# Linear attention: cumulative sum of the gates on 64x64 tiles, state read and update with 64 stationary columns

## The diff under test

The cumulative sum takes each half of the 128 tokens (a chunk) and each half of the head's 128 features by itself: a stationary of 64 rows and 64 columns times a 64x64 triangle, four such matmuls a head in place of one of 128x128. The chunks' results go to different PSUM banks, so a bank now holds one chunk of eight heads, where it held two chunks of four heads; the two exponentials read it in that order and write as before. The update and the read of the state cut their 128 stationary columns in two parts of 64 in place of four of 32.

```diff
+CB = 64
@@ cumsum
                 for h in range(H):
-                    last = nc.tensor.matmul(bank[:, 2 + h // HH, (h % HH) * P:(h % HH + 1) * P],
-                                            gS[:, h * DK:(h + 1) * DK], tril, start=True, stop=True)
+                    for c in range(2):
+                        tok = slice(c * CH, (c + 1) * CH)
+                        for d in range(0, DK, CB):
+                            last = nc.tensor.matmul(bank[d:d + CB, 2 + c, h * CH:(h + 1) * CH],
+                                                    gS[tok, h * DK + d:h * DK + d + CB], tril[tok, tok],
+                                                    start=True, stop=True)
@@ read_state
                 for h in range(H):
-                    for i in range(P // PB):
-                        tok = slice(i * PB, (i + 1) * PB)
+                    for c in range(2):
+                        tok = slice(c * CH, (c + 1) * CH)
                         last = nc.tensor.matmul(bank[tok, 7, h * DV:(h + 1) * DV], qS[:, h, tok],
-                                                eS[:, h, i * PB // CH, :], start=True, stop=True)
+                                                eS[:, h, c, :], start=True, stop=True)
@@ add_keys
                 for h in range(H):
-                    for i in range(P // PB):
-                        d = slice(i * PB, (i + 1) * PB)
+                    for i in range(DK // CB):
+                        d = slice(i * CB, (i + 1) * CB)
                         last = nc.tensor.matmul(bank[d, 6, h * 2 * DV:(h + 1) * 2 * DV], kkT[:, h, d],
                                                 vbd[:, h, :, :].rearrange("p c e -> p (c e)"), start=True, stop=True)
@@ ScalarE, each pass
-                cum = bank[:, 2:4, :].rearrange("p a (h t) -> p (a h) t", t=P)
-                nc.scalar.activation(eN, cum, ACT.Exp, scale=-1.0).then_inc(sems["en_in"], 1)
+                cum = bank[:, 2:4, :].rearrange("p c (h t) -> p h c t", t=CH)
+                nc.scalar.activation(eN.rearrange("p h (c t) -> p h c t", t=CH), cum, ACT.Exp, scale=-1.0).then_inc(sems["en_in"], 1)
...
-                nc.scalar.activation(eB, cum, ACT.Exp).then_inc(sems["eb_in"], 1)
+                nc.scalar.activation(eB.rearrange("p h (c t) -> p h c t", t=CH), cum, ACT.Exp).then_inc(sems["eb_in"], 1)
```

## The program it belongs to

```python
H, DK, DV, CH, SC = 8, 128, 32, 64, 16
gk = log_sigmoid(x @ Wgk1 @ Wgk2 + bgk2) / 16        # per token, head and DK feature
def step(S, inp):                                     # one chunk of 64 tokens
    bq, bk, bv, bg = inp
    Bc = jnp.cumsum(bg, axis=1)
    Blast = Bc[:, -1]
    q_exp = bq * jnp.exp(Blast)[:, None]
    k_exp = bk * jnp.exp(Blast[:, None] - Bc)
    S_new = jnp.exp(Blast)[..., None] * S + jnp.einsum('bchd,bche->bhde', k_exp, bv)
    O_inter = jnp.einsum('bchd,bhde->bche', q_exp, S_new)
    # ... and within sub-chunks of 16 tokens the masked sum of
    # (q * exp(Bc)) . (k * exp(-Bc)), times v
```

## The kernel as it stood

| | before |
|---|---|
| median of two launches | 402.73 us (401.25 to 404.21) |
| profiled execution, its own time | 402.66 us |
| its span, first to last instruction | 400.9 us |
| mean granted TensorE clock | 0.944 |
| TensorE matmul busy | 324.1 us (81%) |
| VectorE busy | 270.9 us (68%) |
| ScalarE busy | 197.3 us (49%) |
| GpSimd busy | 36.2 us (9%) |

### One profiled run, no edit

How to read it: one execution, slowest core, us unless ns; L and a number is a source line. 1 busy time by engine, 2 the same in 40 slices (tenths; PEclk the granted TensorE clock), 3 DMA queues, 4 the chain that set the end, 5 groups by cost and what they waited for, 6 DMA issues and landing times.

```text
span 400.9 us, 8349 instructions
## 1 busy us (share of the span) xinstructions
PE 324.1 (81%) x3386; PEld 208.2 (52%) x3386; DVE 270.9 (68%) x667; ACT 197.3 (49%) x330; POOL 36.2 (9%) x52
## 2 busy tenths in 40 slices
PE   1899999988999989676979667568676776779797
PEld 1386977867797788424544435344223232334444
DVE  6844768768676975788774948966763655667673
ACT  1448665747456464451363586845331330644360
POOL 3000310101011010100003344200000000000000
PEclk9999999999999999996999898986987887999999
DMA  7950000000000000000000000000000000000002
GB/s 236 319 205 2 2 4 0 3 2 2 3 2 3 2 2 3 2 2 0 0 2 0 2 1 2 2 4 0 2 0 2 2 0 4 1 0 2 26 2 79
DMA packets 7341, 9.26 MB, mean 23 GB/s; under 512 B 1300, under 2 KB 6164, under 8 KB 7304
## 3 DMA queue, kind: packets, MB, share of 16 engines
q1 hardware_dynamic: 7304, 8.74, 6.7%
HBM read 7.59 MB, written 1.05 MB: 22 GB/s over the span
## 4 chain that ended last, share of the span: by engine, by line
PE 50%; DVE 32%; ACT 11%; issue 5%; DMA 1%; SPq 0%; POOL 0%; DVEq 0%; ACTq 0%; POOLq 0%
PE bank L375 11%; DVE nmx L1276 7%; PE bank L498 6%; PE bank L510 5%; PE bank L615 5%; PE bank L626 3%; PE bank L466 3%; DVE scratch L1177 2%; DVE region L1185 2%; PE bank L602 2%; PE bank L367 2%; PE bank L400 2%; DVE st L951 2%; PE bank L545 2%; PE bank L578 2%
## 5 line engine op out<-in xcount | busy, mean ns | idle before, releaser
L903 ACT ACTIVATE scratch<-bank 128x1024 f32<-128x1024 f32 x32 | 31.7, 1025 | 55.6 <-PE bank L602 55.5
L1276 DVE TENSOR_REDUCE nmx<-bank 128x2 f32<-128x512 f32 x64 | 40.1, 680 | 19.8 <-PE bank L578 19.7
L498 PE MATMUL bank<-xnT,W 128*128 128x512 f16 (+1 forms) x192 | 43.4, 379 | 2.0 <-DVE scratch L1177 1.9
L578 PE MATMUL bank<-region 96*128 96x256 bf16 x128 | 24.2, 294 | 19.7 <-DVE nmx L1276 16.7
L375 PE MATMUL bank<-xnT,Wq 128*128 128x128 f32 x256 | 32.4, 280 | 4.5 <-DVE scratch L1127 4.5
L375 PE MATMUL bank<-xnT,Wk 128*128 128x128 f32 x256 | 32.7, 283 | 1.3 <-ACT scratch L801 1.2
L375 PEld LDWEIGHTS bank<-xnT,Wq 128*128 128x128 f32 x256 | 29.9, 192 | 7.4 <-DVE scratch L1127 7.0
L375 PEld LDWEIGHTS bank<-xnT,Wk 128*128 128x128 f32 x256 | 31.1, 198 | 4.6 <-ACT scratch L801 3.8
L498 PEld LDWEIGHTS bank<-xnT,W 128*128 128x128 f16 (+1 forms) x192 | 18.3, 100 | 25.8 <-issue 7.7
L510 PE MATMUL bank<-W,region 128*128 128x256 f16 x192 | 26.6, 287 | 5.6 <-DVE region L1185 5.4
L578 PEld LDWEIGHTS bank<-region 96*128 96x128 bf16 x128 | 10.2, 102 | 38.8 <-DVE nmx L1276 30.6
(11 more groups left out here) (154 smaller groups left out, 604.2 us busy)
## 6 DMA issues: line engine op xcount, KB each, us to landing
Wk<-in_wk SPq DMA_DIRECT2D x1, 1024.0 KB, 7.1
Wq<-in_wq SPq DMA_DIRECT2D x1, 1024.0 KB, 7.2
out<-Xe SPq DMA_DIRECT2D x8, 128.0 KB, 1.7
region<-in_w1t SPq DMA_DIRECT2D x1, 704.0 KB, 8.6
region<-in_w2t SPq DMA_DIRECT2D x1, 704.0 KB, 9.5
region<-in_w3t SPq DMA_DIRECT2D x1, 640.0 KB, 9.8
Xe<-in_x SPq DMA_DIRECT2D x4, 128.0 KB, 2.4
Xe<-in_x SPq DMA_DIRECT2D x1, 512.0 KB, 4.1
```

The lines of the kernel that those rows point to most:

```text
L498: last = nc.tensor.matmul(bank[0:r, up_bank(g) + j, :], w[:, k, m * P:m * P + r], xp[:, k, c * HT:(c + 1) * HT], start=(k == 0 and part == ...
L578: last = nc.tensor.matmul(bank[:, a % 2, h2 * T:(h2 + 1) * T], qkT[0:SK, 2 * g + h2, k0 + qt * P:k0 + (qt + 1) * P], qkT[0:SK, QH + g, k0: ...
L903: nc.scalar.activation(prob[:, u % SLOTS, :, :].rearrange("p k n -> p (k n)"), bank[:, b0:b0 + 2, :].rearrange("p a n -> p (a n)"), ACT.Ex ...
L1276: nc.vector.tensor_reduce(nmx[:, a // 8, 2 * g:2 * g + 2], bank[:, a % 2, :].rearrange("p (h k) -> p h k", h=2), AX_X, ALU.max, negate=Tru ...
```

## On the chip

The edit cost 1.5% of the run time.

The changed kernel takes 409.36 us in the median of 11 launches (405.97 to 412.15), the kernel before 405.67 us (401.25 to 409.15, 10 launches): 1.0149 of the time before, 95% interval 1.0096 to 1.0202. It is slower by about 1.5%. Launches of either kernel spread over several us, largely in step with the mean granted clock of TensorE. The ratio leaves out slow launches (over 1.5% above the fastest of the same kernel), so it is not the quotient of the two medians (1.009). Of every kernel one launch was profiled; of the others only the time and the mean clock are known.

A forecast was written before the change was run, and what follows sets the result against it. In the linear attention what ends last was taken to alternate: the cumulative sum in four of eight passes, VectorE's chain in those between. 402.7 - 3.4 (sum) - 0.5 (state's update and read) = 398.8 us, range 395.5 to 402.6.

The forecast's parts named there:

- The tiled cumulative sum was priced at 1.05 us: Linear attention, cumulative sum: 64 records of 64 columns, four at a time, about 1.05 us where it took 1.88.
- the prediction's way to a slower kernel: Cumulative sum: 64 records pass at 60 ns, 3.9 us instead of 1.9; slower by over 2% given chance 0.04.
- The sum was to save 0.85 us in four places: Four of eight linear attention passes, with the cumulative sum on the chain of waits: 0.85 us less each, 3.4 us.
- The wide update and read were to gain 0.1 us a pass: State's update and read in the linear attention: half the records, estimated gain 0.1 us in five passes, 0.5 us.
- A shorter sum is only more idle time there: Linear attention passes whose chain runs through VectorE: a shorter cumulative sum only adds idle time; no time change priced.
- The range left "over one us": Whole kernel: 395.5 to 402.6 us, allowing for launch spread of over one us and a tiled sum that gains nothing.
- The strongest way to the other side: Row halves not together, or loads waiting for matmuls: 2 us more in four passes, about 412 us; over 2% slower 0.04.

## Review

### Why the prediction was wrong

The main cause: TensorE's clock. The changed kernel loses about 6 us of its 409.4 because TensorE is granted 1.2 GHz in place of 2.4 in three stretches of the linear attention (granted clock 0.50), where the kernel before kept 2.4 in its profile. The prediction had no such term.

- The tiled cumulative sum was priced at 1.05 us in place of 1.88, from the state's update, which has as many records of as many columns. It takes 1.09 us: right. The four 64x64 parts do run together: 17 ns a record, where the prediction's way to a slower kernel had 60. In the Trainium skill, page "TensorEngine Tiling (Array Packing)", section "Tiling Modes", tiles load weights and multiply in parallel; the trace agrees, with 64 loads and 64 matmuls in 1.09 us.
- The sum was to save 0.85 us in four places, 3.4 us. Between the kernel before and one with the tiled sum in those four passes alone, the sixth pass (n = 5) went from 16.51 to 15.86 us and the last from 17.96 to 17.22; the first two passes together gave about 1.0 us, since in the second the chain went over to the state's recurrence. That is some 2.4 us: right in kind, 1 us too large.
- The wide update and read were to gain 0.1 us a pass, 0.5 us in all, on the argument that two wide parts at once load and stream as many columns as four narrow ones. The update lost 0.04 us (1.08 for 1.04) and the read 0.36: 1.06 us where 64 narrow records took 0.70. Here the price of the work failed, in its sign. A record of the wide read takes 33 ns and one of the narrow read 11, so half as many records are not faster. The kernel with read and update widened alone took 1.0047 of the time before (interval 0.9997 to 1.0098), and 1.9 us more at equal mean clock.
- Together the two sizes make the change worth about nothing by its work, not 4 us. The changed kernel with the clock held up shows it: with the tiled sum done twice in the passes that VectorE ends, it took 402.2 us in its launches at a mean clock of 0.944, and the kernel before 401.7 at the same clock.
- "A shorter sum is only more idle time there" was the step that failed for the outcome: it put the idle time at nothing. In the passes where VectorE quantises weights, TensorE's idle time rose from 1.36 to 2.08 us and from 1.16 to 1.87. Behind both the clock fell to half, and one pass (key projection to key projection) went from 18.5 us in the kernel with the wide state alone to 21.7, the next from 18.3 to 19.9. The end of the attention (from the last update to the last read) went from 6.0 to 7.5, with no longer idle times than before. That is 3.1 + 1.6 + 1.5 = 6.2 us, against 6.0 us between the two profiled spans. With the sum done twice the same three took 18.5, 18.3 and 6.0 us.
- Neither part of the change does this alone. The tiled sum alone took 0.9955 of the time before and the wide state alone 1.0047, both together 1.0149. Filling the idle time (the sum done twice) brought 6.6 us, 409.4 to 402.8. Putting only the read back to narrow parts, with the idle time still 2.08 us, brought 6.5 us, 402.9: about 2.5 by its work (seven times 0.36), the rest because two of the three slow stretches went and one got half as deep.
- The range left "over one us" for the spread of the launches and started from 402.7 us, the median of two. The kernel before turned out to take 401.2 to 409.3 us from launch to launch, at mean clocks from 0.944 to 0.903. This spread is about twice the 3.9 us that were priced.
- The strongest way to the other side was put at row halves that do not run together, 412 us. The time did end on that side of the forecast, by another mechanism; the row halves ran together.

What stays open: why the clock fell in one place and not in another with the same idle time. The tiled sum alone idled 2.10 us up to 80.2 us without a fall and 1.90 us up to 98.1 us with one. And two kernels whose linear attention was shorter by some 2 us (tiled sum in four passes, 0.9999; tiled sum done twice with a narrow state, 1.0017) had a new slow stretch behind idle times of 1.4 and 1.25 us that the kernel before has too, so their gain did not arrive. Why the wide read takes part was not isolated either: it may be its slower records or the 0.4 us by which it moves what follows. A kernel that only shifts the attention in time, with the work and the idle times of the kernel before, would tell the two apart and was not run. And the places of the fall are known from one launch of each kernel; that none of the changed kernel's 12 launches came above a mean clock of 0.932, while 14 of the 50 of the kernel before had 0.944, says that the loss is not one launch's.

### What to carry to other kernels

Work taken off TensorE where another engine ends last is not always free: look at the idle time that it leaves and at the granted clock behind it. Here filling the gap took the loss away, but no remedy is sure: with the sum shortened only in the passes where TensorE was on the chain, the kernel took 0.9999 of the time before, and no variant came more than 0.5% below it. Price a matmul group by the row with the same stationary width, not only the same number of columns in total. Where the time follows the clock, compare kernels at the same mean clock to see what the work is worth, and count how often each reaches that clock, since a change can move the clock itself.

### What the runs showed of the hardware

- Time per record, from the start of a group to the start of the next: with 32 stationary columns, 11 ns a record at 32 moving columns (64 in 0.70 us) and 16 ns at 64 (1.04 us). With 64 stationary columns, 33 ns at 32 moving columns (32 in 1.06 us) and 34 ns at 64 (1.08 us). Twice the moving columns cost 0.02 us with the wide parts, so they were bound by something else, most likely their loads, which no run here isolates; with the narrow ones they cost 0.34 us.
- By the Trainium skill, page "TensorE: Matmul & The Clock Gate", section "LDWEIGHTS (loading the stationary operand)", a load takes its columns over 1.2, in ns: an estimate of 53 ns for 64 columns one after another. The trace has 33 ns from record to record, less than that estimate, so two wide parts are not loaded strictly one after another; the measurement decides.
- With 64 rows and 64 columns a part, four parts at once, 64 records took 1.09 us, 17 ns each, half the 34 ns of the wide update with its two parts of 128 rows: two row halves load and multiply side by side.
- The clock fell to 1.2 GHz behind single idle times of TensorE of 2.08, 1.90 and 1.87 us in these profiles, up to 1.3 us after TensorE had started again, and did not fall behind one of 2.10 us in another kernel.
- A kernel got 6.6 us faster by doing some 4 us of matmuls a second time, into the same place, while TensorE would have waited: the sum took 2.03 us in place of 1.09 in three passes and 2.53 in the fourth.
